# Two graph-attention layers on one core: h scaled by the root of |w|, weights queued behind x, the last chunk closed block by block

## The edit

h transposed is now kept multiplied by the root of |w|, so g differs from it by the sign of w only, and one VectorE operation by a column of signs makes both parts of g. ScalarE's make_g and VectorE's join_h and low_g are gone. The small loads of w0 and b0 move from ScalarE's queue to SyncE's, behind the first load of x. TensorE's transposes without use at the start grow from 14 to 24, with 6 more behind the first turn of h. The last chunk of layer 1 ends with a round of four pairs instead of two, and each of its blocks is closed and stored by itself, the store by SyncE.

```diff
 EARLY_SUMS, KEEP_BASE0 = 13, 14
-WARM_UP = 14
-JOIN_G, HIGH_G, LOW_G = 7, 8, 12
+WARM_UP, KEEP_WARM = 24, 6
+LAST_PAIRS = 4
+FLIP_G = 12
 CLOSE, MAKE_U = 3, 9
...
         hs_keep = sb("hs_keep", [P, T // 4, HF], F32)
-        gT_hi = [sb(f"gT_hi{r}", [P, CW], F16) for r in range(2)]
-        gT_lo = [sb(f"gT_lo{r}", [P, CW], F16) for r in range(2)]
+        gT = sb("gT", [P, 2, 2, CW], F16)
         h_chunk = sb("h_chunk", [P, CW], F32)
...
         half = sb("half", [P, 1], F32)
+        rw0abs = sb("rw0abs", [P, 1], F32)
+        flip = sb("flip", [P, 1], F32)
+        rroot = sb("rroot", [P, 1], F32)
         scale0 = sb("scale0", [P, KINDS], F32)
...
         shift_ready, h_split = sem("shift_ready"), sem("h_split")
-        hT_joined, g_high, g_low = sem("hT_joined"), sem("g_high"), sem("g_low")
+        flipped = sem("flipped")
         adj_landed = [sem(f"adj_landed{r}") for r in range(ADJ_RING)]
...
             sem(s) for s in ("low_made", "high_made", "elow_made", "res_made", "res_stored"))
+        last_stored = sem("last_stored")
         h1_totaled, h1_spread, base1_kept = sem("h1_totaled"), sem("h1_spread"), sem("base1_kept")
...
             load_x(0)
+            sp.dma_start(w0all[:, 0, :], w0[0:1, :].to_broadcast([P, D])).then_inc(w0_landed, 16)
+            sp.dma_start(w0T[:, 0:1], w0[0:1, :].rearrange("k d -> d k"), allow_slow_non_contiguous=True).then_inc(w0_landed, 16)
+            sp.dma_start(bias0[:, :], b0.rearrange("(a k) -> a k", a=1).to_broadcast([P, KINDS])).then_inc(w0_landed, 16)
             load_x(1)
...
                 load_maskT(g)
+            for j in range(CB):
+                sp.wait_ge(res_made, C + j)
+                sp.dma_start(out[cols((C - 1) * CB + j), :], u[:, j, :]).then_inc(last_stored, 16)
             outside = load_flag(sp)
-            sp.wait_ge(res_stored, 16 * C)
+            sp.wait_ge(res_stored, 16 * (C - 1))
+            sp.wait_ge(last_stored, 16 * CB)
 
...
 
-            for c in range(C):
+            for c in range(C - 1):
                 pool.wait_ge(res_made, c + 1)
...
                     pe.wait_ge(hT_low, g - 1)
-                if g == 2:
-                    pe.wait_ge(g_low, 1)
                 for b in range(CB):
...
                 wait_converted(pe, p)
-                pe.wait_ge(g_low, c + 1)
+                pe.wait_ge(flipped, c + 1)
                 if c == 0:
                     pe.wait_ge(hT_low, k // 2 + 1)
-                g_hi, g_lo = gT_hi[c % 2][:, :], gT_lo[c % 2][:, :]
+                g_hi, g_lo = gT[:, c % 2, 0, :], gT[:, c % 2, 1, :]
                 for i in range(2):
...
 
-            def warm_up():
-                for n in range(WARM_UP):
+            def keep_going(turns):
+                for n in range(turns):
                     nc.tensor.transpose(accs[0][:, cols(n % CB)], ident[:, :], ident[:, :])
...
             pe.wait_ge(ident_set, 4)
-            warm_up()
+            keep_going(WARM_UP)
             turn_h(0)
+            keep_going(KEEP_WARM)
             sum_rho()
...
 
-            def mix1(c, q):
+            def mix1(c, q, pairs):
                 for j in range(CB):
-                    for k in range(q, q + ROUND):
+                    for k in range(q, q + pairs):
                         r = (c * K + k) % SIDE_RING
...
             for c in range(C):
-                for q in range(0, K, ROUND):
-                    pe.wait_ge(sided, 2 * (c * K + q + ROUND))
+                last = K - LAST_PAIRS if c == C - 1 else K
+                for q in range(0, min(K, last + 1), ROUND):
+                    pairs = LAST_PAIRS if q == last else ROUND
+                    pe.wait_ge(sided, 2 * (c * K + q + pairs))
                     if c == 0:
...
                     else:
-                        mix1(c, q)
+                        mix1(c, q, pairs)
                     if c == 1 and q == K - ROUND:
...
                 act.wait_ge(h_turned, g + 1)
-                nc.scalar.activation(hT_hi[:, cols(g, CW)], turned_to(g), ACT.Copy, accum_out=h_part[:, g:g + 1]).then_inc(hT_high, 1)
+                nc.scalar.activation(hT_hi[:, cols(g, CW)], turned_to(g), ACT.Copy, scale=root[:, :], accum_out=h_part[:, g:g + 1]).then_inc(hT_high, 1)
 
...
                 act.wait_ge(hT_high, 1)
-                act.wait_ge(root_ready, 1)
-                nc.scalar.activation(squares, hT_hi[:, 0:CW], ACT.Square, scale=root[:, :]).then_inc(squared, 1)
+                nc.scalar.activation(squares, hT_hi[:, 0:CW], ACT.Square).then_inc(squared, 1)
 
...
                                      ).then_inc(exped, 1)
-
-            def make_g(c):
-                if c:
-                    act.wait_ge(hT_joined, c)
-                nc.scalar.activation(gT_hi[c % 2][:, :], h_chunk[:, :] if c else turned_to(0), ACT.Copy, scale=w0n[:, 0:1]).then_inc(g_high, 1)
 
...
 
-            nc.scalar.dma_start(w0all[:, 0, :], w0[0:1, :].to_broadcast([P, D])).then_inc(w0_landed, 16)
-            nc.scalar.dma_start(w0T[:, 0:1], w0[0:1, :].rearrange("k d -> d k"), allow_slow_non_contiguous=True).then_inc(w0_landed, 16)
-            nc.scalar.dma_start(bias0[:, :], b0.rearrange("(a k) -> a k", a=1).to_broadcast([P, KINDS])).then_inc(w0_landed, 16)
             act.wait_ge(consts_set, 6)
...
             make_h(0)
-            act.wait_ge(w_ready, 1)
+            act.wait_ge(root_ready, 1)
             keep_turned(0)
-            make_g(0)
             square()
...
                         table_high(c - 2, k - TABLE_HIGH[0])
-                if k == HIGH_G and c + 1 < C:
-                    make_g(c + 1)
 
...
             def scale_u(c, j):
-                act.wait_ge(mixed1, CB * ((c + 1) * (K // ROUND) - 1) + j + 1)
+                rounds = (c + 1) * (K // ROUND) - (LAST_PAIRS // ROUND if c == C - 1 else 1)
+                act.wait_ge(mixed1, CB * rounds + j + 1)
                 wait(act, v_added, CB * (c - 1) + j + 1)
...
                 nc.scalar.activation(low, low, ACT.Exp).then_inc(elow_made, 1)
+
+            def exp_low_last(j):
+                act.wait_ge(low_made, C + j)
+                nc.scalar.activation(low[:, j, :], low[:, j, :], ACT.Exp).then_inc(elow_made, 1)
 
...
                 scale_u(C - 1, j)
+                if j >= 1:
+                    exp_low_last(j - 1)
             outside = load_flag(act)
-            exp_low(C - 1)
+            exp_low_last(CB - 1)
 
...
                 dve.wait_ge(hT_high, g + 1)
-                if g == 0:
-                    dve.wait_ge(g_high, 1)
-                nc.vector.tensor_tensor(hT_lo[:, cols(g, CW)], turned_to(g), hT_hi[:, cols(g, CW)], ALU.subtract).then_inc(hT_low, 1)
-
-            def join_h(c):
+                nc.vector.scalar_tensor_tensor(hT_lo[:, cols(g, CW)], turned_to(g), root[:, :], hT_hi[:, cols(g, CW)],
+                                               ALU.mult, ALU.subtract).then_inc(hT_low, 1)
+
+            def flip_g(c):
                 dve.wait_ge(hT_low, c + 1)
-                nc.vector.tensor_tensor(h_chunk[:, :], hT_hi[:, cols(c, CW)], hT_lo[:, cols(c, CW)], ALU.add).then_inc(hT_joined, 1)
-
-            def low_g(c):
-                dve.wait_ge(g_high, c + 1)
-                nc.vector.scalar_tensor_tensor(gT_lo[c % 2][:, :], h_chunk[:, :] if c else turned_to(0), w0n[:, 0:1], gT_hi[c % 2][:, :],
-                                               ALU.mult, ALU.subtract).then_inc(g_low, 1)
+                nc.vector.tensor_scalar(gT[:, c % 2, :, :], hT[:, :, cols(c, CW)], flip[:, :], None, ALU.mult).then_inc(flipped, 1)
 
...
                 nc.vector.tensor_scalar(w0abs[:, :], w0abs[:, :], LEAST_W0, None, ALU.max).then_inc(w_ready, 1)
+
+            def prepare_scales():
+                dve.wait_ge(w_ready, 2)
                 nc.vector.tensor_scalar(slope0[:, :], scale0[:, 0:1], SLOPE, None, ALU.mult)
...
                 nc.vector.tensor_scalar(shift[:, 4:5], bias0[:, 0:1], TOP0, None, ALU.add)
-                link(nc.vector.tensor_scalar(shift[:, 5:6], bias0[:, 0:1], SLOPE, TOP0, ALU.mult, ALU.add))
-                dve.wait_ge(w_ready, 2)
+                nc.vector.tensor_scalar(shift[:, 5:6], bias0[:, 0:1], SLOPE, TOP0, ALU.mult, ALU.add)
+                link(nc.vector.reciprocal(rw0abs[:, :], w0abs[:, :]))
+                link(nc.vector.tensor_tensor(flip[:, :], w0n[:, 0:1], rw0abs[:, :], ALU.mult))
 
...
                 dve.wait_ge(hT_high, GROUPS)
-                nc.vector.tensor_reduce(h_total[:, :], h_part[:, :], AX.X, ALU.add).then_inc(h_totaled, 1)
+                dve.wait_ge(root_ready, 1)
+                link(nc.vector.reciprocal(rroot[:, :], root[:, :]))
+                link(nc.vector.tensor_reduce(h_total[:, :], h_part[:, :], AX.X, ALU.add))
+                nc.vector.tensor_tensor(h_total[:, :], h_total[:, :], rroot[:, :], ALU.mult).then_inc(h_totaled, 1)
 
...
             norm(0)
+            prepare_scales()
             norm_stats(1)
...
             low_turned(0)
-            low_g(0)
+            flip_g(0)
```

(42 more changed lines are left out.)

## The computation

```python
h = jnp.maximum(_layernorm(x), 0.0)
# layer 0: for each kind k: e[k] = leaky_relu((h * W[k]) @ h.T + b[k]); adj says which kind an edge has
alpha = jnp.where(adj == 1, e[0], neg)
...
x = x + softmax(alpha) @ h
h = jnp.maximum(_layernorm(x), 0.0)
# layer 1
hw = h @ W
e = leaky_relu((hw @ a1)[:, None] + (hw @ a2)[None, :])
attention = softmax(jnp.where(adj > 0, e, NEG))
x = x + elu(attention @ hw)
```

## The kernel as it stood

| | before |
|---|---|
| median of three executions | 706.57 us (705.28 to 707.09) |
| profiled execution, its own time | 705.24 us |
| span of the profiled execution | 703.3 us |
| TensorE matmul busy | 676.7 us (96%) |
| VectorE busy | 627.7 us (89%) |
| ScalarE busy | 570.4 us (81%) |
| GpSimd busy | 53.9 us (8%) |
| TensorE busy between 693.0 and 703.3 us | 1.41 us |
| mean of one logits matmul (L534, 512 columns, f16) | 381 ns |

### Profiler output for the unedited kernel

How to read it: one execution, slowest core, us unless ns; L and a number is a source line. 1 busy time by engine, 2 the same in 40 slices (tenths; PEclk the granted TensorE clock), 3 DMA queues, 4 the chain that set the end, 5 groups by cost and what they waited for, 6 DMA issues and landing times.

```text
span 703.3 us, 17248 instructions
## 1 busy us (share of the span) xinstructions
PE 676.7 (96%) x7009; PEld 554.9 (79%) x7009; DVE 627.7 (89%) x1051; ACT 570.4 (81%) x743; POOL 53.9 (8%) x72
## 2 busy tenths in 40 slices
PE   4899999999999999999999999989999999999994
PEld 2588877777777777777777777889988888888884
DVE  4789799899999999999999999997999889898883
ACT  3998788888888889889888888887989779687661
POOL 3441001001001001001001001010000000000000
PEclk9999999999999999999999999999999999999998
DMA  8878576867677687776777777826997776786900
GB/s 250 289 237 269 181 223 228 266 198 244 222 242 225 229 261 244 242 234 220 240 240 238 218 241 234 209 62 122 176 197 175 172 175 153 169 195 135 196 16 18
DMA packets 210243, 142.17 MB, mean 202 GB/s; under 512 B 135344, under 2 KB 176880, under 8 KB 210160
## 3 DMA queue, kind: packets, MB, share of 16 engines
q1 hardware_dynamic: 209088, 138.85, 69.3%
q0 software_dynamic: 640, 2.10, 0.9%
q10 hardware_dynamic: 432, 0.07, 0.1%
HBM read 71.77 MB, written 35.68 MB: 153 GB/s over the span
## 4 chain that ended last, share of the span: by engine, by line
PE 68%; DVE 13%; issue 11%; ACT 5%; DMA 1%; POOL 1%; ACTq 0%; POOLq 0%; DVEq 0%
PE accs L687 11%; PE zp L689 11%; PE accs L563 9%; PE zp L538 5%; PE zp L534 5%; PE zp L536 5%; PE zp L535 5%; ACT gentle L807 3%; PE accs L566 3%; PE accs L567 3%; PE accs L569 3%; DVE split L1121 2%; DVE prob L1110 2%; PE accs L662 2%; PE zp L676 2%
## 5 line engine op out<-in xcount | busy, mean ns | idle before, releaser
L806 ACT ACTIVATE steep<-zp,shift,scale 128x1024 f32<-128x1024 f32 x128 | 153.9, 1203 | 61.3 <-PE zp L538 61.2
L689 PE MATMUL zp<-tables,split 128*128 128x258 f16 x784 | 173.0, 272 | 0.0
L687 PE MATMUL accs<-tables,mask 128*128 128x258 f16 x784 | 173.0, 273 | 0.0
L904 ACT ACTIVATE steep<-s_b,st 128x512 bf16<-128x512 f32 x256 | 161.2, 710 | 4.5 <-DVE split L1261 4.0
L807 ACT ACTIVATE gentle<-zp,shift,slope 128x1024 f32<-128x1024 f32 x128 | 153.3, 1198 | 0.0
L538 PEld LDWEIGHTS zp<-far,mask 128*128 128x128 bf16 x1024 | 79.1, 98 | 61.0 <-issue 1.1
L566 PE MATMUL accs<-hcat,split 128*128 128x129 f16 x672 | 119.5, 219 | 3.5 <-DVE split L1121 3.5
L567 PE MATMUL accs<-hcat,split 128*128 128x128 f16 x672 | 119.7, 222 | 0.0
L569 PE MATMUL accs<-hcat,split 128*128 128x129 f16 x672 | 119.3, 218 | 0.0
L1110 DVE TENSOR_TENSOR prob<-steep,gentle 128x1024 f32<-128x1024 f32 x84 | 102.4, 1219 | 14.2 <-ACT gentle L807 13.2
L1260 DVE TENSOR_TENSOR mask<-steep,adj_in 128x1024 bf16<-128x1024 bf16 x128 | 87.8, 686 | 19.7 <-PE zp L689 11.5
(11 more groups left out here) (179 smaller groups left out, 1018.8 us busy)
## 6 DMA issues: line engine op xcount, KB each, us to landing
adj_in<-in_adj_dram SPq DMA_DIRECT2D x64, 1024.0 KB, 6.2
mask_kept<-mask SPq DMA_DIRECT2D x64, 512.0 KB, 3.3
xs<-in_x_dram SPq DMA_DIRECT2D x8, 256.0 KB, 8.0
s_b<-st_kept SPq DMA_DIRECT2D x8, 256.0 KB, 4.1
out_dram<-u POOLq DMA_DIRECT2D x8, 256.0 KB, 4.7
adj_in<-mask_kept SPq DMA_TRANSPOSE x32, 6.4
w0all<-in_L_gnn_W_dram SPq DMA_DIRECT2D x1, 192.0 KB, 5.1
a1b<-in_L_gnn_a_dram SPq DMA_DIRECT2D x1, 128.0 KB, 4.2
```

What stands on the lines that cost most here:

```text
L687: nc.tensor.matmul(U[j][:, 0:HT], over[:, r, blk], tables[:, 0, t, :], start=False, stop=(t == T - 1), skip_group_check=True)
L689: mm = nc.tensor.matmul(V[j][:, 0:HT], under[:, under_slot(c * K + k), blk], tables[:, 1, t, :], start=False, stop=(t == T - 1), skip_grou ...
L806: nc.scalar.activation(steep[:, r, :], zp[r][:, :], ACT.Exp, bias=shift[:, 8:9], scale=scale0[:, 0:1])
L904: ins = nc.scalar.activation(relu[:, n % RELU_RING, i * CW:(i + 1) * CW], s_b[:, c % 2, :], ACT.Relu, bias=st[:, t, 1:2])
```

## Timing with the edit

New time over old: 0.9943, so faster.

| | before | after |
|---|---|---|
| median time | 706.57 us (705.25 to 707.09, 5 executions) | 702.57 us (700.74 to 702.94, 5 executions) |
| profiled execution, its own time | 705.24 us | 702.57 us |
| its span | 703.3 us | 700.8 us |

The ratio of the times is 0.9943, with a 95% interval of 0.9924 to 0.9961: 4.0 us less. The two profiled executions differ by only 2.5 us in span.

The account below looks back on a forecast made before the run. The prediction took TensorE, busy 676.7 of 703.3 us, as the bound, so only opening and end could move much. End 1.3 + 1.2, opening 0.8 and between them 0.3 made 3.6 us less: 703.0 us, range 701.0 to 705.0.

Parts of the forecast that it names:

- the end: After the last matmul: VectorE's closing 1.3 us shorter and the last store 1.2 us shorter, 2.5 us together.
- the steady part: Between the opening and the end: lighter VectorE and ScalarE work is hidden behind TensorE, giving 0.3 us.
- the opening: Start of the kernel, where TensorE idles: less work for the first g, partly offset by other waits, counted at 0.8 us.
- lighter VectorE and ScalarE work is hidden behind TensorE: Between the opening and the end: the removed VectorE and ScalarE work gives only 0.3 us.
- each block closed almost as fast as TensorE delivers it: Last chunk: 2.2 us of VectorE work per block against blocks 1.8 us apart; VectorE ends near 698.4 instead of 699.69.
- a shorter store: End: storing one 64 KB block from SyncE's queue takes 2.4 us instead of 3.6 for 256 KB from GpSimd's, 1.2 us less.
- The start of VectorE's work: Last chunk: with blocks finishing 1.8 us apart, VectorE starts its closing work near 689.7.
- the shorter making of the first g: Opening: one ScalarE scaling and VectorE's gT_lo pass (0.74 us) go, a sign change of perhaps 0.4 us comes.
- The danger that was named: Opening: three weight loads delay x's second group and first adjacency block over a microsecond; with only the store's gain, about 706.3 us.
- the idle turns would mostly be off the path: Opening: longer idle turns may halve the first logits matmul's excess, 0.61 us against a 0.38 mean, mostly off the path.

## Looking back

### Why the total was right and its parts were not

The forecast was 703.0 us (701.0 to 705.0), 3.6 us less than before; 702.57 us was measured. The sum came out near by luck: its largest part, the end with 2.5 us, was nothing, and its smallest, 0.3 us for the steady part, was most of the gain.

**The main cause.** The kernel is faster because ScalarE no longer makes g in the middle of each chunk of layer 0. In the kernel before, VectorE joined the parts of h, ScalarE waited for that and scaled the result (0.72 us), and only then took the next pair's exponentials, 1.01 us after its operation before instead of 0.15. VectorE, which was busy without a break from the next maximum to the late split, never caught up, and some 9 us later TensorE waited 0.37 us for that split. Its mixing started 0.76 us after the matmuls ahead instead of 0.22, and a chunk took 54.17 us instead of 53.62. Five runs bear on this:

- With the two operations and the wait between them put back into the changed kernel, a chunk took 54.18 us and the time was 706.86 us.
- With only two VectorE operations of the removed sizes put back, a chunk took 53.62 us, so VectorE's lighter load by itself is not the cause. The time was 703.46 us, 3.4 us below the kernel with both put back.
- With only a ScalarE copy that waits for nothing put back, a chunk took 53.93 us: the place on ScalarE alone makes 0.31 of the 0.55 us. The other 0.24 us equal the later start of the exponential, 1.01 against 0.77 us; that they are the wait for VectorE is read from the timelines.
- With the new g alone and nothing else of the change, the kernel took 702.26 us (0.9944 of the time before, against 0.9943 for the whole change): within the noise all of the gain.
- With the new end alone it took 705.57 us, a ratio of 1.0002.

Six chunks at 0.55 us are 3.3 us. With the 0.9 us that the opening gained in the two traces that makes 4.2 us, against 4.0 us between the medians.

**The step that failed first: "lighter VectorE and ScalarE work is hidden behind TensorE", 0.3 us.** The prediction held that only the opening and the end could move, as TensorE is busy elsewhere. This step measured 3.3 us, or 3.42 us between the two traces. The page before showed the clue, in the row of the mixing matmuls: 3.5 us of idle time ahead of them, ended by VectorE's split. It is seven waits, one in each chunk of layer 0 from the second to the seventh (0.48 us once, 0.37 or 0.38 us after that) and one of 1.09 us at the layers' boundary. The same row after has 1.1 us, the one at the boundary. Page rows of the kernel before and after:

```profile
L566 PE MATMUL accs<-hcat,split 128*128 128x129 f16 x672 | 119.5, 219 | 3.5 <-DVE split L1121 3.5
```

```profile
L575 PE MATMUL accs<-hcat,split 128*128 128x129 f16 x672 | 119.5, 218 | 1.1 <-DVE split L1129 1.1
```

The Trainium skill says under "Perfetto Trace Analysis", section Optimization Strategy, that a gap which repeats on the engine that should be saturated can mean that buffers are too few. The gap repeated here, six times at 0.37 to 0.48 us, and in this case buffers were not its cause: it went with the order of work on ScalarE, with every ring as it was.

**The step that failed next: the end, forecast at 2.5 us less.** The prediction had each block closed almost as fast as TensorE delivers it, and a shorter store. With the end changed alone the ratio was 1.0002: nothing. The start of VectorE's work was right; it began 4.7 us ahead of the last block's scaling. Three terms were mis-sized. A block was put at 2.2 us of VectorE and took 2.50 us, which is 1.2 us over four blocks; TensorE delivers one each 1.76 us, so VectorE falls further behind with each. The last block's output addition came after 0.70 us of idle time, 0.60 us later after the operation ahead of it than in the other blocks. In the kernel's text only the load of the flag for the general path stands between the two; no run moved it, so this cause is argued. In the kernel before, the flag load stands at the same place, while ScalarE's exponential ran until 698.96, and the addition started at 699.00. So VectorE ended 0.75 us later after the last scaling than before, where 1.3 us less were forecast. The store was put at 2.4 us, for which the kernel before has no row, and took 2.86 us: its gain was 0.76 us where 1.2 us were forecast, and the two cancel.

Short operations are poor value, as two rows show: the same addition took 0.69 us at 128x516 (before, at 695.48) and 0.29 us at 128x129 (after, at 695.33), so a quarter of the width costs 42% of the time. The Trainium skill says under "VectorE: DVE Perf Modes", section on the TRN2 errata, that operations which read SBUF pay a fixed extra per instruction, so that many small tiles pay it many times; by that rule the trace agrees, with 4 x 0.29 = 1.16 us against 0.69 us.

**The opening, forecast at 0.8 us less.** The first exponential moved from 19.06 to 18.13, 0.93 us, so the size was near, but only a third of it is what the prediction argued with. That was the shorter making of the first g: from ScalarE's first normalised h to the first exponential it is 9.34 us before (9.72 to 19.06) and 9.02 us after (9.11 to 18.13), 0.32 us less, and with the new g alone it is 8.97 us. The other 0.61 us stand ahead of it. VectorE's first operation on w0 from the timeline before, and its first operations on x and on w0 from the timeline after:

```profile
7.93 0.29 DVE L1031 TENSOR_REDUCE scale<-w0all 128x1 f32<-128x128 f32 x1 [0.29 <-DMA bias<-in_L_gnn_b_dram]
```

```profile
3.77 0.87 DVE L1002 BATCH_NORM_STATS2 stat<-xs 128x6 f32<-128x128 f32 x4 [3.77 <-DMA xs<-in_x_dram]
...
7.69 0.29 DVE L1032 TENSOR_REDUCE scale<-w0all 128x1 f32<-128x128 f32 x1 [2.64 <-DMA bias<-in_L_gnn_b_dram]
```

VectorE has x's first group at 3.77 instead of 6.36, but this gains nothing: on VectorE the group's normalisation stands behind the operations on w0, and these wait 2.64 us for the small loads, which land 0.24 us earlier than before. Another 0.35 us come from four small operations of the scales, which now stand behind that normalisation. Openings scatter, though: with the opening as before the first exponential started at 19.06 in one profile and 19.29 in another, with that of the change between 18.03 and 18.75, and most of this scatter is there before the first h. So of the opening's gain only the 0.3 us of g are sure. The danger that was named, the weight loads holding up x's second group, did not show: VectorE took it up at 9.60 without a wait, against 9.53 before. That the idle turns would mostly be off the path was right: with the old number of turns the kernel took 702.93 us. They did not make the first logits matmul faster, which took 0.61 us as before.

**Why the two profiles differ by 2.5 us and the medians by 4.0.** In the changed kernel's profile the third pair's logits ran at half clock (0.63 us each instead of 0.38). Windows of 20 to 30 us, before and after (granted clock third from the end):

```profile
20.00:30.00 10.00, 7.43 (x54) 4.61 (x55) 7.69 (x23) 10.00 (x19) 4.12 (x6) 1.00 1.00 332
```

```profile
20.00:30.00 10.00, 8.17 (x47) 4.42 (x46) 6.90 (x15) 9.02 (x17) 4.23 (x6) 0.83 1.05 391
```

The lead of 0.93 us at the first exponential had turned into 0.81 us behind by pair 13, 1.7 us lost; from the second chunk on the clock was full in both. Ahead of the third pair TensorE had idled about 1.7 us in both kernels (1.75 before, 1.72 after), and only the one profile shows a fall. The fall is in the profiles of the changed kernel with the short turns (25.57 to about 28.8 us) and of the new g alone, and not in those of the end alone, of the ScalarE copy put back and of both removed operations put back. (With the two VectorE operations put back the third pair's logits, at 24.63, ran at full clock too.) So the longer turns neither bring it nor keep it away, and the new g does not bring it each time. That it is a matter of the single execution, and that the two groups of times of the kernel before, 1.6 us apart, are executions with and without it, fits these numbers. It also closes the sum: spans of the kernel before are 703.1 to 703.5 or 704.7 to 705.1 us, those of the changed kernel 699.0 or 700.1 to 701.2, so group against group the change gives some 4 us (703.3 - 699.0 = 4.3 in the faster), about the 3.4 us of the chunks and the 0.9 us of the opening. The mean granted clock on record was 0.995 to 0.998 in the faster executions of the kernel before and 0.985 to 0.995 in the slower ones. But no profile of its slower group was taken; it is argued, not shown.

### What to carry to other kernels

A short wait of the busiest engine that comes back in every round is worth following upstream over several operations: here a wait of TensorE of 0.37 us, which cost 0.55 us a chunk, was caused 9 us earlier by an operation of another engine that itself waited for a third. An operation put between two urgent ones on an in-order engine costs its own time and its wait, so ask what stands behind it, not how busy the engine is on average. Closing work block by block paid nothing here, where an engine closed a block in 2.50 us and the next was delivered after 1.76 us: count each short operation with its measured time, and look for a flag load that has lost its cover. A load that lands earlier gains nothing while its consumer stands behind another one that waits: x's first group came 2.6 us earlier and was used 0.6 us earlier.

### What the runs showed that was not expected

- Time and span need not keep their distance. It was 1.7 to 2.0 us in six of the kernels and 3.4 to 3.9 us in the two that had VectorE operations put back in layer 0 (a median of 703.46 us for spans of 698.9 to 700.7). What happens outside the span no view shows, and why it differs stays open; comparisons between kernels are safer with both numbers.
- The longer turns, 2.19 to 7.57 us instead of 2.19 to 5.44 us, did not keep the clock. In the changed kernel's profile, windows of 8 to 11 and 12 to 18 us:

```profile
8.00:11.00 3.00, 1.19 (x5) 0.62 (x6) 2.64 (x20) 1.65 (x4) 1.15 (x7) 1.00 1.08 375
12.00:18.00 6.00, 4.17 (x16) 2.01 (x17) 4.44 (x17) 2.25 (x6) 1.69 (x6) 0.50 1.11 330
```

  It was full when the turns had ended and at half, 1.2 of 2.4 GHz, from 12 to 18 us, after TensorE had idled for 2.08 us ahead of the first turn of h at 9.65. The first pair's logits, at 14.44, found it there: 0.61 us for a matmul that takes 0.38 us at full clock. All four profiles with the longer turns show half clock from 12 to 18 us.
- The four profiles with the short turns read a granted clock of 1.00 in that stretch, and yet their first logits matmuls took 0.61 to 0.63 us too. Ahead of about 18 us the durations of matmuls say more there than the column.
